# Seven pieces of side work in the sine MLP, and a later wait for an accumulating bank

## What was changed

In the jobs of the sine MLP the two pieces that held two parts each are parted, and the seven pieces stand behind tiles 1 to 7; the scan's `ssm_h` moves from tile 3 to 5, `in0_norm` from 4 to 6, `ssm_bc` from 6 to 7, and `ssm_z` stays behind the last tile. In `mlp`, which both MLPs use, the wait for the accumulating bank moves from ahead of all tiles to the iteration of the first product into it, and there ahead of that iteration's `feature_out`.

```diff
             def mlp(seq, up, w_in, src, down, w_out, ready, extra, lag, first=0, source=None):
-                acc_bank = g.wait_free(pe, seq, down)
                 for m in range(KF + lag):
+                    if m == lag:
+                        acc_bank = g.wait_free(pe, seq, down)
                     if first <= m < KF:
                         feature_out(seq, up, w_in, src, m, source)
                     if m >= lag:
...
-                jobs = {1: [lambda: add_product(step, seq, "proj", fsum, fsum),
-                            lambda: ln_stats(seq, LN_MLP, lambda t: fsum[:, t, :])],
-                        2: [lambda: ln_apply(seq, LN_MLP, fsum, x1, step), step.wait,
-                            lambda: ln_stats(seq, LN_IN0, lambda t: x1[:, t, :])],
-                        3: if_more(ssm_h),
-                        4: [in0_norm],
-                        6: if_more(ssm_bc),
+                jobs = {1: [lambda: add_product(step, seq, "proj", fsum, fsum)],
+                        2: [lambda: ln_stats(seq, LN_MLP, lambda t: fsum[:, t, :])],
+                        3: [lambda: ln_apply(seq, LN_MLP, fsum, x1, step), step.wait],
+                        4: [lambda: ln_stats(seq, LN_IN0, lambda t: x1[:, t, :])],
+                        5: if_more(ssm_h),
+                        6: [in0_norm],
+                        KF - 1: if_more(ssm_bc),
                         KF: if_more(ssm_z)}
```

## The program it belongs to

```
ln  = (x - mean) / sqrt(var + 1e-5)
x = ln(x + L0_attn(x))   # h = softplus(ln(x)*w); h += ssm(h) (16 states, a scan over 512 tokens)
                         # return h + W_proj @ gelu(W_fc @ (ln(h)*w2)),  W_fc 1024x256
x = ln(x + L0_ffn(x))    # causal attention, 16 heads of 16; then 8 experts, the top two weighted
x = ln(x + L1_attn(x))   # attention without a mask, LoRA added to its weights
x = ln(x + L1_ffn(x))    # the sine MLP:
    hidden = x @ W1 + b1
    q = hidden + amp * sin(theta + 0.1 * hidden)      # amp, theta: one number per feature
    out = relu(q) @ W2 + b2                           # W1 256x1024, W2 1024x256
```

## The kernel as it stood

| | us |
|---|---|
| median of three runs | 5535.47 (5531.25 to 5542.85) |
| the profiled execution, its own time | 5552.59 |
| its span in the profile | 5550.8 |
| TensorE matmuls busy in it | 4205.2 (76%) |
| VectorE busy | 3639.9 (66%) |
| ScalarE busy | 2171.5 (39%) |
| GpSimd busy | 1487.2 (27%) |
| mean granted clock of TensorE | 0.857 of full speed |

### Its profile

The page is one execution under the profiler, slowest core; times in us unless marked ns, Lnnn a source line. Parts: engine busy times, 40 slices in busy tenths (PEclk is TensorE's granted clock), DMA queues, the critical chain, the costliest instruction groups (busy, mean ns, idle before and its releaser), DMA issues.

```text
span 5550.8 us, 64945 instructions
## 1 busy us (share of the span) xinstructions
PE 4205.2 (76%) x18704; PEld 2044.5 (37%) x18704; DVE 3639.9 (66%) x6504; ACT 2171.5 (39%) x3141; POOL 1487.2 (27%) x1371
## 2 busy tenths in 40 slices
PE   1578777787777877777787777877777787777877
PEld 0233424343243433424334243433434334243443
DVE  4476676767667576775766767576775767757545
ACT  2234433243443434434343433434434344333424
POOL 5242231413213142330412313142231423314100
PEclk7689888798888988889897887988889888898988
DMA  2110211202111011211202112021111112112011
GB/s 91 52 46 18 58 50 47 56 11 56 49 51 54 21 48 45 58 46 45 60 9 58 50 47 56 11 58 47 52 52 32 51 31 58 46 45 61 4 39 39
DMA packets 134092, 250.73 MB, mean 45 GB/s; under 512 B 16112, under 2 KB 87600, under 8 KB 121152
## 3 DMA queue, kind: packets, MB, share of 16 engines
q1 hardware_dynamic: 133696, 245.97, 16.3%
HBM read 185.09 MB, written 59.24 MB: 44 GB/s over the span
## 4 chain that ended last, share of the span: by engine, by line
PE 41%; DVE 21%; issue 13%; ACT 8%; DMA 8%; SPq 4%; POOL 3%; DVEq 1%; ACTq 0%; POOLq 0%
PE ps_u L540 8%; DVE mx L1193 6%; PE ps_u L651 4%; PE ps_u L523 4%; PE ps_u L763 4%; PE ps_u L629 3%; DMA qkT<-scratch 3%; DMA qkT<-m_rows 3%; PE ps_o L523 3%; PE ps_u L729 3%; DVE state L1063 3%; PE ps_o L670 3%; ACT wide L893 2%; SPq L447 2%; DMA scratch<-wide 2%
## 5 line engine op out<-in xcount | busy, mean ns | idle before, releaser
L1193 DVE TENSOR_REDUCE mx<-ps_u 128x2 f32<-128x1024 f32 (+3 forms) x1024 | 1007.7, 1017 | 257.3 <-PE ps_u L632 124.6
L893 ACT ACTIVATE wide<-ps_u 128x1024 f32<-128x1024 f32 (+3 forms) x1024 | 849.1, 863 | 693.9 <-PE ps_u L654 379.3
L1482 POOL TENSOR_TENSOR cs<-state,c_row 128x512 f32<-128x512 f32 x480 | 620.0, 1292 | 1704.5 <-DVE state L1063 1704.5
L629 PE MATMUL ps_u<-qkT 96*128 96x512 bf16 (+3 forms) x2048 | 711.1, 430 | 329.4 <-DMA qkT<-scratch 209.7
L651 PE MATMUL ps_u<-qkT 99*128 99x512 bf16 (+3 forms) x2048 | 627.4, 386 | 154.4 <-DMA qkT<-m_rows 115.0
L1486 POOL TENSOR_TENSOR acc<-acc,cs 128x512 f32<-128x512 f32 x480 | 613.0, 1277 | 71.4 <-POOL cs L1482 65.6
L670 PE MATMUL ps_o<-wide,v_strip 128*32 128x512 f32 (+3 forms) x4096 | 496.6, 559 | 26.4 <-ACT wide L893 26.4
L819 ACT ACTIVATE decay<-ssm_xn,a_neg 128x512 f32<-128x512 f32 x512 | 346.7, 717 | 350.4 <-DVE state L1063 298.6
L629 PEld LDWEIGHTS ps_u<-qkT 96*128 96x128 bf16 x2048 | 205.8, 113 | 721.8 <-issue 265.7
L763 PE MATMUL ps_u<-w_exp,fT 128*128 128x512 f32 x832 | 400.4, 628 | 0.0
L651 PEld LDWEIGHTS ps_u<-qkT 99*128 99x128 bf16 x2048 | 198.3, 106 | 499.8 <-issue 206.8
(11 more groups left out here) (208 smaller groups left out, 6434.8 us busy)
## 6 DMA issues: line engine op xcount, KB each, us to landing
qkT<-scratch SPq DMA_DIRECT2D x384, 256.0 KB, 4.9
c_row<-c_rows SPq DMA_DIRECT2D x256, 256.0 KB, 3.3
scratch<-wide SPq DMA_DIRECT2D x128, 384.0 KB, 4.6
x_tok<-in_x SPq DMA_DIRECT2D x16, 512.0 KB, 3.5
out<-base SPq DMA_DIRECT2D x16, 512.0 KB, 3.2
qkT<-m_rows SPq DMA_DIRECT2D x384, 4.0 KB
w_exp<-in_w_exp SPq DMA_DIRECT2D x1, 2048.0 KB
w_fc<-in_w_fc SPq DMA_DIRECT2D x1, 1024.0 KB
```

What stands on the lines that cost most here:

```text
L629: mm = pe.matmul(bank[:, j, 0:n], qT[0:KQK, h, qt * P:(qt + 1) * P], kT[0:KQK, h, 0:n], start=True, stop=bool(l))
L893: act.activation(prob[i % 2][:, u, :, 0:n], bank[:, :, 0:n], ACT.Exp, scale=QK_SCALE).then_inc(g.evac["main", "act"], 1)
L1193: dve.tensor_reduce(mx[:, qt, h:h + 2], bank[:, :, 0:n], AX.X, ALU.max).then_inc(g.evac["main", "dve"], 1)
L1482: pool.tensor_tensor(dst, state[half][:], c_row[n % 2][:], ALU.mult).then_inc(state_used, 1)
```

## Expected

The prediction took TensorE's work to bound the sine MLP stretch, with what follows hanging on its end. From 5535 us it took 84 for the sine MLP and 32 for the gelu MLP: about 5420 us, range 5365 to 5480.

## On the chip

Faster: a run takes 2.3% less time than it did.

| | before | after |
|---|---|---|
| median us | 5537.52 (5531.25 to 5542.85, 4 runs) | 5407.34 (5404.26 to 5424.72, 4 runs) |
| ratio after / before | | 0.9772, 95% interval 0.9748 to 0.9795 |
| span of the profiled execution | 5550.8 | 5405.8 |
| VectorE busy | 3639.9 | 3638.4 |
| TensorE matmuls busy | 4205.2 | 4130.8 |

The kernel is 130 us faster. VectorE does the same work to 2 us, and TensorE runs the same 18,704 matmuls in 74 us less of busy time, so part of the gain is clock.

The account below looks back on a forecast made before the run.

Parts of the forecast that it names:

- TensorE waits for VectorE's tile in the sine MLP, and pays again by a low clock: Sine MLP, each pass: three long waits of TensorE for VectorE's tile, 7.1 us, plus 1.6 us of slow clock.
- The stretch can't fall below TensorE's or VectorE's work: Sine MLP: TensorE's work, about 28.5 us at full clock, bounds it; 31 us expected, saving 84 us over 14 passes.
- Double pieces and the early scan rows as causes: Sine MLP: two waits follow double pieces behind tiles 1 and 2, the third the scan's rows put too early.
- The wait at the head of the gelu MLP: Gelu MLP start: up to 4.2 us a pass from the bank's wait; half counted, 2.1 us, fifteen times, 32 us.
- Nothing is given back later: After the sine MLP: all that follows hangs on the stretch's end, so none of its gain is lost again.
- The way to the other side: MLP's end: later ssm_h, ssm_bc cost 1 us a pass beyond the tiles' gain; about 5550 us; slower, chance 0.03.

## Afterwards

### Why the prediction was right

The main cause of the measured outcome: VectorE finishes the tiles of the sine MLP in time for TensorE, above all tile 6, because the rows of the next sequence's scan (`ssm_bc`) stand behind it and no longer ahead of it. That line alone, moved in the kernel before, took it from 5535.7 to 5471.4 us, half of the 130 us; all seven pieces alone took it to 5452.6; the later wait for the accumulating bank alone to 5496.0; both together to 5407.3.

- *TensorE waits for VectorE's tile in the sine MLP, and pays again by a low clock.* Right. In one pass its waits of 1.72, 1.96 and 3.39 us became at most 1.38, and the groups of eight products behind them went from up to 2.97 to 1.99 us. The granted clock of the stretch rose from 0.91 to 1.00; the higher of its two levels is 2.4 GHz, the lower 1.2. The Trainium skill, page "TensorE: Matmul & The Clock Gate", Part 1, has it that the lower level is the default and activity releases it; in this trace the lower level came back after the waits of 1.96 and 3.39 us. The price was set too low: 1.6 us of slow clock counted only the groups right behind the waits, and two more groups of the pass (2.97 us for 1.88, 1.79 for 1.12) added 1.8 us.
- *The stretch can't fall below TensorE's or VectorE's work; it will take 31 us instead of 37.2, 6 us a pass.* Right: 30.6 us. The limit given for TensorE, 28.5 us, was too high, as the stretch after holds 27.5 us of its work; the 27.9 us of VectorE stood (27.8 after). The seven pieces alone brought 83.1 us, 5.9 a pass over 14, where the sum had 84. That the two agree so closely is in part luck: the stretch itself became 6.6 us shorter, 93 us over 14 passes. The profiled execution of the kernel before took 5552.59 us, 17 above the median, so sums read from it come out high.
- *Double pieces and the early scan rows as causes, unweighted.* The runs give the weights. With only the scan's rows moved behind the end of tile 6 the gain was 64.3 us, of 83.1 with all seven pieces placed anew, so the parted double pieces and the moves of `ssm_h` and `in0_norm` added 18.8 us; which of these added it no run tells apart. The rows cost twice over: VectorE waited 3.32 us for TensorE's product and then worked 2.75 us on it, with tile 6 behind both. With the seven pieces in place and only the rows put back ahead of tile 6, behind the layer norm `in0_norm`, their product was ready, and the second cost alone, with the clock, still gave up 50.2 us.
- *The wait at the head of the gelu MLP: half of 4.2 us, as the loop's jump may hide the rest; 32 us.* The mechanism was right, as far as the jump can be told as the cause from the 13 passes that it precedes; the size was somewhat low, and half was a guess. With the later wait alone the kernel took 5496.0 us, 39.7 less, 2.6 for each of the 15 sequences and not 2.1. In the 13 passes behind a jump, 1.0 to 1.5 us of idle time stay where 2.63 us stood. The clock's share varies: the eight products behind the wait took about 5.4 us in 9 of 15 passes before and 3.69 in the other 6, and after the change 3.69 in all 13. A pass with the low clock gains 1.3 + 1.7 = 3.0 us, one without it 1.3. From the last products of "wo1" to the first product into the bank, the 15 starts of the gelu MLP take 135.9 us together before and 100.0 after, 2.4 us less each.
- *Nothing is given back later.* Held, as far as the pass can be followed. Aligned at the last output projection, the first product of the next attention starts 9.66 us earlier (1590.77 before; 1541.45 + 39.66 = 1581.11 after): 3.04 us of it are there when the sine MLP begins, 6.62 come in it. Fourteen such passes would make 135 us, against 130 measured. Over all 14 periods of the two profiled executions, from "wo1" to "wo1", the mean is 336.2 us before and 326.2 after, 9.9 us apart, so what is gained in the two stretches arrives at the end of the pass, and little is won or lost elsewhere.
- *The way to the other side, that the later scan steps delay the products at the end of the MLP.* It did not come: the last of them starts 9.66 us earlier in the pass. A small wait of TensorE for the scan's bank, 0.71 us, is new there; waits of this kind grew from 5.6 us in 2 cases to 15.6 in 16 over the whole kernel.

### What to carry to other kernels

Side work on an engine that feeds another is placed by two questions for each piece: is its input made by then, and which of the tiles behind it is the other engine about to ask for? Move first the piece that waits itself, behind the tile that the other engine waits for; here that one piece brought 64.3 us and placing all the others anew 18.8 more. When a wait ahead of TensorE is shortened, look at the length of the products behind it as well, and in several passes: behind the wait of 2.63 us the clock was 1.7 of the 3.0 us gained in nine passes, and nothing in six.

### What the runs showed of the hardware

- At the jump back in the hardware loop each engine stands idle for a different time. VectorE's idle time at this place is 3.0 us in a later pass against 0.22 us on entering the loop (3.25 and 0.22 in the kernel before). TensorE's is 1.0 to 1.5 us in the 13 passes behind a jump and none on entering, and it had been hidden under a wait of 2.63 us. ScalarE's, ahead of its table load, is 1.26 us in the pass read and 0.02 on entering. The Trainium skill, page "Advanced Engine Details and Errata", section "Control Flow Timing", gives a branch as about 51 ns and one with a comparison as about 108 ns; the idle times of 1.29 and 3.00 us are 12 and 28 times the larger figure. Whether they are the branch, the reading of registers or the fetching of the loop's first instructions, these runs don't tell.
- The length of the wait just before does not by itself tell the clock behind it. Behind the same wait of 2.63 us at the same place of the program the granted clock was 0.68 in one pass and 1.00 in another. Behind a wait of 1.96 to 1.98 us in the sine MLP eight products took 2.42 us or more for all 15 sequences in the kernel before, and 1.99 us in 11 of 15 when only the bank's wait had been moved. Behind waits of 1.0 to 1.72 us the products at these places were fast in every pass read; behind 3.39 and 4.13 us they were slow in every pass. What else decides, these runs don't tell.
